# Attention sums packed by one product with a fixed 0/1 matrix instead of eight transposes

## The edit

A fixed matrix `pick` (128 x 128, zeros and ones) is made once at the start. Its first 64 columns pick the 16 sums of every head out of the 32 rows of that head; its other 64 columns pick that head's denominator, once for each channel. One fp32 product of `pick` with o_sb (512 columns) replaces the first four transposes. VectorE then takes the reciprocal of 64 partitions x 512 denominators (before: 128 partitions x 16), multiplies 64 x 512 (before: 128 x 256), and leaves the result in SBUF (o_sb), where `add_conv` reads it; the four transposes back are gone. The bank X is free for the next product after `normalise`, not after `add_conv`.

```diff
+        pick = sb("pick", [P, 2, NH, D])
...
-                def turn_out(t):
+                def pack_out(t):
                     pe.wait_ge(s_oev, t.nF + 2)
                     pe.wait_ge(s_vke, t.nL + (2 if t.L else 1))
                     pe.wait_ge(s_mxe, t.nR + (2 if t.R else 1))
-                    pe.wait_ge(s_att, t.nF + 4)
-                    for c in range(KC):
-                        mm = pe.transpose(X[:, P * c:P * c + P], o_sb[:, P * c:P * c + P], ident[:, :])
-                    mm.then_inc(s_ot, 1)
-
-                def turn_back(t):
-                    pe.wait_ge(s_on, t.nF + 2)
-                    settle(pe)
-                    for c in range(KC):
-                        mm = pe.transpose(X[0:HB, P * c:P * c + P], on_sb[:, c, :], ident[:, :])
-                    mm.then_inc(s_bt, 1)
+                    pe.wait_ge(s_on, t.nF + 1)
+                    pe.matmul(X, pick[:, :, :, :].rearrange("p a j d -> p (a j d)"), o_sb[:, :],
+                              start=True, stop=True).then_inc(s_ot, 1)
...
                 def normalise(t):
                     dve.wait_ge(s_ot, t.nF + 2)
-                    dve.wait_ge(s_bt, t.nF + 1)
-                    turned = X.rearrange("p (c j x) -> p c j x", c=KC, j=NH)
-                    dve.reciprocal(rec[:, :, :], turned[:, :, :, D]).then_inc(s_rec, 1)
+                    dve.reciprocal(o_sb[HB:P, :], X[HB:P, :]).then_inc(s_rec, 1)
                     dve.wait_ge(s_rec, t.nF + 2)
-                    dve.tensor_tensor(on_sb[:, :, :].rearrange("p c (j d) -> p c j d", j=NH),
-                                      turned[:, :, :, 0:D],
-                                      rec[:, :, :].unsqueeze(3).broadcast_to([P, KC, NH, D]),
-                                      ALU.mult).then_inc(s_on, 1)
+                    dve.tensor_tensor(o_sb[0:HB, :], X[0:HB, :], o_sb[HB:P, :], ALU.mult).then_inc(s_on, 1)
 
                 def add_conv(t):
-                    dve.wait_ge(s_bt, t.nF + 2)
+                    dve.wait_ge(s_on, t.nF + 2)
                     dve.wait_ge(s_cv, t.nF + 2)
                     for a in range(2):
                         ins = dve.tensor_tensor(
                             att_view(t.F, a),
-                            grid(X[0:HB, 256 * a:256 * a + 256], t.F),
+                            grid(o_sb[0:HB, 256 * a:256 * a + 256], t.F),
                             grid(cv_out[HB * a:HB * a + HB, t.F.v, :], t.F), ALU.add)
...
+            pool.memset(pick[:, :, :, :], 0.0).then_inc(s_id, 1)
+            pool.wait_ge(s_id, 3)
+            for a in range(2):
+                pool.affine_select(out=pick[:, a, :, :], in_=pick[:, a, :, :], compare_op=ALU.not_equal, fill=1.0,
+                                   base=-D * a, pattern=[[-32, NH], [a - 1, D]], channel_multiplier=1) \
+                    .then_inc(s_id, 1)
```

More of the change, by code:

```diff
@@ L160, in build @@
         mxb = sb("mxb", [2 * U, P], FP16)
-        rec = sb("rec", [P, KC, NH])
-        on_sb = sb("on_sb", [P, KC, HB])
+        pick = sb("pick", [P, 2, NH, D])
         stat = sb("stat", [P, 2, 8, 6])
@@ L234, in build @@
         s_mxt, s_sm, s_st = sem("max_turned"), sem("max_scores"), sem("scores")
-        s_pv, s_ot, s_bt = sem("values_summed"), sem("out_turned"), sem("out_turned_back")
+        s_pv, s_ot = sem("values_summed"), sem("out_packed")
         s_f2t, s_w2o = sem("fc2_turned"), sem("fc2_out_made")
@@ L241, in build @@
         d_bm, d_y = sem("d_bias_made"), sem("d_experts")
-        PE_OWNS = {1: [s_vk, s_ot, s_bt, c_t2, c_f1, d_tr, d_bm],
+        PE_OWNS = {1: [s_vk, s_ot, c_t2, c_f1, d_tr, d_bm],
                    2: [s_mxt, a_tr, c_y, d_gt],
@@ L516, in _ @@
             pe.wait_ge(s_w, DMA * n_weights)
-            pe.wait_ge(s_id, 2)
+            pe.wait_ge(s_id, 5)
             for f in range(NF):
@@ L645, in slot @@
                         if g == 2 and t.F:
-                            turn_out(t)
+                            pack_out(t)
                         if g == 0 and t.F:
@@ L661, in slot @@
                             turn_v(t)
-                        if g == 2 and t.F:
-                            turn_back(t)
                 pipeline(pe, b, slot)
@@ L839, in slot @@
                             act.wait_ge(s_pv, KC * t.nF + KC + 16)
-                            act.wait_ge(s_ot, t.nF + 1)
+                            act.wait_ge(s_att, t.nF + 4)
                             act.copy(o_sb[:, :], O).then_inc(s_oev, 1)
```

## The computation

```python
def _lepe_attn(q, k, v, cw, cbias, H_sp, W_sp):          # once for each branch
    ...
    qw = to_win(q) * scale                               # (windows, 4 heads, 512, 16)
    kw = to_win(k)
    ...
    lepe = jax.lax.conv_general_dilated(vwin, cw, (1, 1), 'SAME', feature_group_count=cb)
    ...
    attn = jax.nn.softmax(jnp.einsum('whnd,whmd->whnm', qw, kw), axis=-1)
    o = jnp.einsum('whnm,whmd->whnd', attn, vw) + lepe
```

## Baseline

| | |
|---|---|
| three timed runs, median | 6289.29 us |
| profiled execution, its own time | 6276.12 us |
| span of its profile | 6274.3 us |
| busy over the span: PE, DVE, ACT, POOL | 89%, 69%, 61%, 60% |
| busy from 400 to 800 us (attention alone): PE, DVE, ACT, POOL | 392.98, 317.73, 294.26, 303.02 us |
| granted TensorE clock from 400 to 800 us | 1.00 |

### Its profile

One profiled execution on the slowest core, in us unless ns is written; L12 is line 12 of the kernel. 1 busy time (PEld: TensorE's weight loads), 2 busy tenths in 40 slices (PEclk: granted clock), 3 DMA queues, 4 the chain that ended last, 5 costly groups with the idle time before them and its releaser, 6 DMA issues. The chain is left out here.

```text
span 6274.3 us, 106957 instructions
## 1 busy us (share of the span) xinstructions
PE 5612.9 (89%) x28078; PEld 1977.1 (32%) x28078; DVE 4342.1 (69%) x9217; ACT 3853.0 (61%) x8341; POOL 3750.5 (60%) x6810
## 2 busy tenths in 40 slices
PE   0699999897899999996999998969999989888888
PEld 0322222344222222443222223442222224334443
DVE  4577788554777887445778885547778865477776
ACT  6677777535577777336777774356777763355554
POOL 4677777313777776126777773147777751166666
PEclk9899999999899999998999999989999999899998
DMA  8111111111111111111111111111111111111111
GB/s 224 39 39 39 39 39 39 39 47 37 38 39 39 39 39 31 51 44 36 39 39 39 39 39 40 45 35 41 39 39 39 39 40 43 44 44 41 44 44 31
DMA packets 386492, 278.80 MB, mean 44 GB/s; under 512 B 88721, under 2 KB 352721, under 8 KB 386001
## 3 DMA queue, kind: packets, MB, share of 16 engines
q1 hardware_dynamic: 386000, 273.13, 18.6%
HBM read 86.17 MB, written 50.33 MB: 22 GB/s over the span
## 5 line engine op out<-in xcount | busy, mean ns | idle before, releaser
L984 DVE TENSOR_REDUCE mx<-ps 128x2 f32<-128x1024 f32 x2048 | 2413.4, 1221 | 738.8 <-PE ps L560 730.3
L828 ACT ACTIVATE work<-ps 128x512 f32<-128x512 f32 x4096 | 2227.8, 599 | 721.9 <-PE ps L572 687.7
L572 PE MATMUL ps<-work 98*128 98x512 f16 (+1 forms) x4096 | 1346.9, 385 | 32.4 <-ACT work L828 7.9
L1279 POOL TENSOR_TENSOR cv_acc<-cv_acc,cv_tmp 128x192 f32<-128x192 f32 (+1 forms) x1792 | 1126.5, 629 | 0.0
L582 PE MATMUL ps<-work,vaug 128*20 128x512 f32 x8192 | 1080.5, 599 | 36.5 <-ACT work L828 3.8
L1273 POOL TENSOR_SCALAR cv_tmp<-vT,cw 128x192 f32<-128x192 f32 (+1 forms) x2048 | 893.2, 439 | 319.7 <-POOL cv_acc L1279 319.7
L870 ACT ACTIVATE work<-ps,cols 128x512 f32<-128x512 f32 x512 | 351.8, 687 | 758.8 <-PE ps L678 755.3
L1189 POOL TENSOR_TENSOR lnr<-mv,konst 128x4 f32<-128x4 f32 (+1 forms) x320 | 64.0, 200 | 1135.5 <-DVE mv L952 1107.0
L560 PE MATMUL ps<-work 64*128 64x512 f16 x4096 | 633.3, 388 | 117.1 <-DMA work<-parts 80.2
L572 PEld LDWEIGHTS ps<-work 98*128 98x128 f16 (+1 forms) x4096 | 335.3, 97 | 1183.2 <-ACT work L828 736.1
L738 PE MATMUL ps<-work,att 128*128 128x512 f32 x1024 | 523.1, 653 | 22.9 <-DVE imgT L1154 22.9
(11 more groups left out here) (127 smaller groups left out, 6938.7 us busy)
## 6 DMA issues: line engine op xcount, KB each, us to landing
work<-parts SPq DMA_DIRECT2D x4096, 32.0 KB, 2.0
work<-in_x SPq DMA_DIRECT2D x32, 512.0 KB, 5.5
xn_scratch<-work SPq DMA_DIRECT2D x32, 512.0 KB, 4.3
work<-xn_scratch SPq DMA_DIRECT2D x128, 128.0 KB, 2.6
imgT<-xn_scratch SPq DMA_DIRECT2D x128, 128.0 KB, 2.8
imgT<-in_x SPq DMA_DIRECT2D x128, 128.0 KB, 2.7
x_scratch<-imgT SPq DMA_DIRECT2D x128, 128.0 KB, 2.3
att<-x_scratch SPq DMA_DIRECT2D x32, 512.0 KB, 4.5
```

The source lines that it names most:

```text
L572: pe.matmul(ST[u % 2], kcat[0:depth_of(j), t.T.q, head(j), P * i:P * i + P], qcat[0:depth_of(j), t.T.q, head(j), :], start=True, stop=True ...
L828: act.activation(probs[:, u % 8, :], ST[u % 2], ACT.Exp).then_inc(s_exp, 1)
L984: dve.tensor_reduce(mx[:, t.M.q % 2, :, 0, 2 * g + p], SM[p], AX.X, ALU.max, negate=True) \
L1279: pool.tensor_tensor(acc[cut], acc[cut], tmp[(n - 1) % 2][cut], ALU.add).then_inc(s_cvc, 1)
```

## Timing with the edit

The kernel now needs 11.6% more time.

The changed kernel takes 7012.99 us (median of four runs, 7012.19 to 7022.93) against 6282.74 us before: a ratio of 1.1163, 95% interval 1.1145 to 1.1181. It is slower, as forecast, but by 730 us where 480 were forecast, and it lies above the range.

What follows compares the result with a forecast made beforehand. The prediction took a ring through VectorE and TensorE to bound the kernel: 16.1 us a slot, 1.9 over 14.2, or 480 us over 256 windows. It forecast 6770 us, 6560 to 7000 in 8 of 10 cases.

Steps and rivals of the forecast that it cites:

- That VectorE decides, and not TensorE: Attention slot: VectorE, 11.3 us busy with about 2.9 to spare, would work about 14.4 us, over the old 14.2 us period.
- The reciprocal's length: VectorE's reciprocal of 512 elements a partition: 5.75 ns for each further element, 3.1 us where it was 0.25.
- The ring's sum: One slot through VectorE and TensorE without overlap: 2.4 + 3.8 + 2.4 + 0.3 + 7.2 = 16.1 us, 1.9 over 14.2.
- TensorE's own gain: One fp32 product on TensorE in place of eight transposes: between nothing and 0.2 us a slot.

## Review

### Why the prediction was right in direction and too small

The main cause of the loss is the reciprocal. The change hands it each denominator sixteen times over, as 64 partitions x 512 instead of 128 x 16: 3.36 us a window instead of 0.25. The changed kernel took 7012.99 us; with a plain multiplication of the same shape in the reciprocal's place it took 6354.31, against 6276.31 before. So 659 of the 737 us go with the reciprocal.

**That VectorE decides, and not TensorE: right.** The prediction let VectorE's longer work set the pace, though TensorE was the busiest engine before (393 of 400 us). With the plain multiplication VectorE was still idle for 1.7 us of a slot (the pipeline's step for one window, 14.37 us), and the reciprocal's 2.67 us more on VectorE cost 2.59 us a slot. Spare time of an engine isn't all free where the engines hand work to each other in a ring: TensorE can't write the score products of one group, whose maxima VectorE takes, before VectorE has reduced the group before.

**The reciprocal's length: somewhat small.** The prediction drew a line through 202 ns for 8 elements and 248 ns for 16, 5.75 ns an element, 3.1 us for 512. Measured were 3.36 us, 6.3 ns an element from 16 to 512. The two short ones differed by 46 ns, too little to carry a line to 512 exactly, but enough to tell a slow operation: 3.36 us is about five times the 0.69 us of the plain multiplication of the same 512. The Trainium skill, "VectorE: DVE Perf Modes", First, the fixed hardware budget, says that the reciprocal is an iterative divide with a repeat count of 8. Taken as one cycle for each repeat, with the clock of 0.96 GHz of that page's Specifications, that gives an estimate of 4.3 us for 512 elements. The trace has 3.36 us, by the same clock an estimated six cycles an element, and the measurement decides.

**The ring's sum: the step that failed.** The ring runs through the four groups of a slot: VectorE's reductions of group 1, the division (`normalise`: reciprocal and multiplication), the reductions of group 2, and then the way to group 1 of the next slot. For that last way the prediction went from group 2's reductions over TensorE alone: 0.3 us for group 3's products and 7.2 us of TensorE's work in order to group 1's products, 7.5 us together, and said nothing of what VectorE still has to do on that stretch. Measured from the end of group 2's reductions to the start of group 1's are 8.2 us (616.27 to 624.47). The longer way is VectorE's: `add_conv` (the sum with the convolution) 1.2 us, group 3's reductions 2.4, the split of the maxima (two small operations) 1.4 until TensorE can transpose them (621.26), then 2.8 of TensorE's work to group 1's products and 0.4 until VectorE has them. With normalise at 4.0 us instead of 3.8 the ring closes at 2.4 + 4.0 + 2.4 + 8.2 = 17.0 us instead of 16.1. So of the 0.9 us a slot that the sum lacked, 0.2 lie in the division and 0.7 in the path that it left out.

Two of these VectorE pieces had grown, and the prediction kept neither in view. `add_conv` now takes both operands from SBUF and went from 0.84 to 1.27 us; the split's first operation took 1.15 us instead of 0.30 in the same branch, and ended when GpSimd's product of the same moment did (619.84 + 1.15 = 620.99 against 619.81 + 1.16 = 620.97). With the product left in PSUM, the same operation took 0.17 us in a slot where GpSimd was idle. The Trainium skill, "SBUF — State Buffer", SBUF: two separate sides, says that GpSimd and VectorE share a pair of ports, which VectorE needs in a two-port mode, or with two SBUF inputs against a GpSimd operation that reads SBUF; whichever starts first has it for its whole instruction, and the other one blocks. The trace agrees with that: 0.17 us alone, 1.15 us beside GpSimd's product, which had started 0.03 us earlier. The split's first operation has a single SBUF input, so that the rule needs the two-port mode here, which the trace does not name. That this stretch lies on the ring was shown by leaving the product in PSUM: `add_conv` went back to 0.85 us, the split's first operation took 0.34 us and no longer met GpSimd's product, and a slot at full clock took 16.49 us instead of 16.96. There the last way took 7.59 us with TensorE at work all along, close to the 7.5 of the prediction: what it had for TensorE was right, and what was missing was VectorE's longer way.

**What no step held: the clock.** The kernel with the product left in PSUM was none the faster for its shorter ring (7014.93 us against 7012.99). In ten slots that were followed, TensorE stood 2.37 us before group 3's products in each, and in four of them the four products behind that wait took 1.03 us instead of 0.61 and the slot 17.83 to 18.04 us; the granted clock there, read in one of them, was 0.50 (the lower level, 1.2 GHz). What the shorter ring gave went into these slots. In the changed kernel itself the wait is 2.24 us, and one of ten slots is such (17.73 us, with a clock of 0.50 from 564.6 to 567.0 us), which makes the mean slot 17.03 us from 513.79 to 684.12 us of its trace. Against 14.09 us in the first branch and 14.21 in the second before, that is an estimated 2.9 us x 256 windows = 740 us, about the 737 measured.

**TensorE's own gain: none.** The prediction allowed up to 0.2 us a slot. One product of about 1.0 us replaces transposes that held TensorE 0.56 and 0.47 us, and with the reciprocal out of the way the slot was 0.28 us longer than before, 78 us in all. Keeping the product in PSUM as well left it so (6358.82 us). The rows put it in group 3's score products, the second of which waits for its exponential; that the place of the one product in TensorE's order brings this about was read from the rows and not tried.

The reciprocal is as dear without the new hand-off: one of 64 x 512 added to the kernel before, with all eight transposes in place, brought 7121.16 us (one run) against 6276.31. There the ring closed by another path: TensorE stood 2.88 us at the transposes back, in its own order.

### What to carry to other kernels

A slow operation of VectorE should see each value once: reciprocals go before a spread, as in the kernel before, not behind it. Whether the packing product would pay with the reciprocal ahead of it, no run here tells. In these rows the reciprocal's time went with the free size of one partition: 202 ns for 8, 248 for 16, 3360 for 512. Slack of an engine on a ring is not to be taken from its idle share: here 2.67 us more on VectorE, with 1.7 idle, cost 2.59. Write the ring out over every engine that both ends pass through, and take the longest way at each place where two meet, not the way that looked busiest before. And two operands that move to SBUF may cost more than a busy row shows, where GpSimd works at the same time: `add_conv` took 1.27 us so, and 0.85 with one operand in PSUM.

### What was not expected of the hardware

The reciprocal took 3360 ns for 512 elements in every one of 256 instructions (3360 to 3362), beside 0.69 us for a multiplication of the same shape and place. A VectorE operation of 16 elements a partition took 0.17 us with GpSimd idle and 1.15 us beside a GpSimd product, with which it ended. A stop of TensorE of 2.24 to 2.37 us was followed by the lower clock in some slots and not in others with the same stop; what picks the slots these runs don't tell.
